# Decoder kernel, second layer: transposed keys from unsplit weights, low halves without GpSimd, padding mask by an identity product

## The chip, the cores and the metric

One Trainium2 chip. The same program runs on 8 cores, each on one batch entry of 128 tokens and 512 features. The metric is the device time in microseconds of the slowest core. Engines are named TensorE (PE in the rows), VectorE (DVE), ScalarE (ACT), GpSimd (POOL) and SP, the queue that issues the DMAs.

## The reference

Six layers in a row, each on a layer norm of the running x and added to it: self attention on weights stored as 4-bit codes with scales, cross attention (the second layer, called CROSS0 in the kernel), a two-of-eight expert layer, a narrow self attention, a second cross attention (CROSS1), and a linear layer with adapters. The second layer computes, in short, for 32 heads of 128:

```python
x = _rmsnorm(hidden_states, ln_weight)
h_q = (x @ w_q.T).reshape(b, lq, H, DH)
h_k = (key_value_states @ w_k.T).reshape(b, lk, H, DH)
h_v = (key_value_states @ w_v.T).reshape(b, lk, H, DH)
score = jnp.einsum('bqhd,bkhd->bhqk', h_q, h_k) + position_bias[None]
score = jnp.where(m, score, -jnp.inf)
score = jnp.where(m, jax.nn.softmax(score, axis=-1), 0.0)
attn = jnp.einsum('bhqk,bkhd->bqhd', score, h_v)
return hidden_states + attn.reshape(b, lq, H * DH) @ w_out.T
```

It has four weights of 4096 by 512 in float32, 8.4 MB each; `key_value_states` is the context, the same for all steps.

## The kernel before

**Blocks.** All weights come as blocks of 512 by 512 numbers (1.05 MB), in one order written in `block_order` and `step_blocks`. A cross attention has 8 steps of 4 heads. In steps 2 to 6 of the second layer step s has the blocks q (queries of s), k (keys of s+1), o (output of s-2) and v (values of s+1). k0 and v0 are projected in the last steps of the first layer, k1 just ahead of the second.

**The stream of weights** (`WeightStream`). SP loads block n in two halves (`load`, L199) into one of 5 raw slots, number n modulo 5; it issues in order, and the load of block n waits until block n-5 has left that slot. A product is made in three parts of the fast float32 format: input high by weight high, input low by weight high, input high by weight low (`product`, L126). So each block outside the first layer is split: ScalarE writes the rounded high part, one instruction per half block (`high`, L229). The low part is the difference: GpSimd makes tiles 0 and 1, one instruction each (`low_gpsimd`, L237), VectorE tiles 2 and 3 in one instruction (`low_vector`, L247). The split block has 5 slots of its own, freed when TensorE has used the block. A raw slot is free when the low parts are made. `split_end` says how far ahead of a task ScalarE, VectorE and GpSimd split: in the second layer up to five blocks behind it.

**A step on TensorE** (`attention`, from L759): the keys of the step are turned (four transposes of `k_tok`), then come the products of q, k and the first eight of o, the turns of the last step's probabilities and of the queries, the last four products of o, the attention product (`attend`, L719), the scores (L705) and the products of v. Each engine has its own program, written in order by hand, and waits on counting semaphores.

**Keys before.** The product of k (L132, L137) leaves keys by token in a bank `proj0` or `proj1`; ScalarE copies them into `k_tok` (L906); TensorE turns them into `turn1` (L569); VectorE copies that into `kT_step` (`keys_of_step`, L1265), which the scores read.

**ScalarE in a step** (from L967): reads the queries into `q_tok`, makes high halves up to the k block ahead, reads the keys, makes the high halves of the o block ahead, copies the turned probabilities (`probs_back`, L911), copies the queries (L947), high half, attention output (L929), high half, exponentials (L920), two high halves.

**VectorE in a step** (`cross_attention_step`): copies the keys, scales the probabilities (L1238), three low halves (L247), adds the bias to the scores (L1219) and takes the maxima (L1222), the low half of the attention output (L1203), copies the values (L1313), one more low half. Behind it stand in step 2 the low half of some small weights (L1303) and in step 3 the choice of an adapter (L1318 to L1322).

**Mask.** GpSimd adds the padding mask to the position bias of each step (`mask_heads`, L1479) ahead of VectorE's sum.

## Time and profile before

| | us |
|---|---|
| median of 3 runs | 430.31 (427.24 to 430.39) |
| profiled execution, its own time | 431.3 |
| span of its slowest core (4) | 429.7 |
| spans of all cores | 419.3 to 429.7 |
| TensorE busy | 394.4 (92%) |
| VectorE busy | 295.6 (69%) |
| ScalarE busy | 241.5 (56%) |
| GpSimd busy | 214.9 (50%) |

All times in rows are microseconds from the start of the slowest core's span. The second layer lasts from about 142 to 277. A float32 product shows as two matmul records, one of the fast format as one. In rows of the chain of waits records don't overlap, so four products of 512 columns read 0.94; in the rows in order of time the same records overlap, and a group's length is from its first start to its last end. PEclk, or the clock, is the granted TensorE clock as a share of full speed: 0.50 is the lower of its two levels (1.2 and 2.4 GHz).

### The profile page before, as it was taken

The numbers are of one execution on the slowest core, as the hardware profiler recorded it, in microseconds if no ns is written. First come the engines' busy times: TensorE is split into PE (matmuls) and PEld (weight loads), VectorE is DVE, ScalarE is ACT, GpSimd is POOL, SyncE is SP. The second block draws the span as 40 slices with busy tenths as digits, with TensorE's granted clock in tenths as the row PEclk, the third lists the DMA queues.
The fourth block names the chain that finished last, engine by engine and source line by source line (L and its number), as shares of the span: only waits on it lengthen the run. The fifth ranks groups of instructions, "written<-read, shape, count | busy, mean of one in ns | idle before, by whom it ended". The sixth has DMA issues, their size and how long they took to land.

```text
span 429.7 us, 6373 instructions; the slowest of 8 cores (419.3 to 429.7 us)
## 1 busy us (share of the span) xinstructions
PE 394.4 (92%) x1686; PEld 286.2 (67%) x1686; DVE 295.6 (69%) x409; ACT 241.5 (56%) x541; POOL 214.9 (50%) x151
## 2 busy tenths in 40 slices
PE   2899999999999597999699999898999989999996
PEld 2355554555566376878588887676678777888764
DVE  2688565765544988999998979555794457668733
ACT  4013433344666676986777778256562366778630
POOL 0012111110436799999989988444800186555401
PEclk9899999999999988999888888778887788889999
DMA  6989886554887999989999998754465048893000
GB/s 198 283 252 249 186 275 193 193 173 135 238 252 230 259 306 278 339 230 249 336 301 307 301 254 256 211 149 87 109 202 140 3 138 191 260 212 83 0 2 24
DMA packets 26738, 86.82 MB, mean 202 GB/s; under 512 B 4128, under 2 KB 4896, under 8 KB 26704
## 3 DMA queue, kind: packets, MB, share of 16 engines
q1 hardware_dynamic: 26704, 86.42, 70.6%
q8 instruction: 15, 0.25, 0.2%
q14 instruction: 19, 0.16, 0.1%
HBM read 86.14 MB, written 0.26 MB: 201 GB/s over the span
## 4 chain that ended last, share of the span: by engine, by line
PE 70%; DVE 15%; issue 6%; DMA 4%; SPq 1%; ACT 1%; POOL 1%; DVEq 0%; ACTq 0%; POOLq 0%
PE proj_bank L132 13%; PE proj_bank L137 7%; PE y_bank L132 7%; PE proj_bank L148 6%; PE y_bank L148 6%; PE score_bank L705 5%; DVE weights_split L247 5%; PE y_bank L137 4%; PE turn_bank L569 4%; DMA weights_raw<-weights_k 4%; PE outT_bank L727 3%; PE probsT_bank L569 3%; PE outT_bank L719 2%; PE outT_bank L724 2%; PE proj_bank L564 2%
## 5 line engine op out<-in xcount | busy, mean ns | idle before, releaser
L237 POOL TENSOR_TENSOR weights_split<-weights_raw,weights_split 128x512 fp32r<-128x512 f32 x114 | 178.1, 1591 | 55.2 <-ACT weights_split L229 55.2
L229 ACT ACTIVATE weights_split<-weights_raw 128x1024 fp32r<-128x1024 f32 x114 | 115.7, 1052 | 26.0 <-PE y_bank L137 12.0
L247 DVE TENSOR_TENSOR weights_split<-weights_raw,weights_split 128x1024 fp32r<-128x1024 f32 x57 | 106.6, 1886 | 12.7 <-ACT weights_split L229 10.7
L1474 POOL TENSOR_TENSOR q_tok<-direct,crossed 128x512 f32<-128x512 f32 x9 | 12.3, 1370 | 72.2 <-DVE crossed L1180 71.7
L132 PE MATMUL proj_bank<-weights_split,contextT 128*128 128x512 f32 x160 | 45.0, 423 | 3.0 <-DVE weights_split L247 3.0
L148 PE MATMUL y_bank<-weights_raw,v_step 128*128 128x512 f32 x88 | 45.0, 610 | 0.0
L132 PE MATMUL proj_bank<-weights_split,xT 128*128 128x512 f32 x144 | 40.9, 430 | 1.7 <-DVE weights_split L247 1.5
L132 PE MATMUL y_bank<-weights_split,outT 128*128 128x512 f32 x144 | 39.2, 418 | 0.3 <-ACT outT L929 0.2
L132 PEld LDWEIGHTS proj_bank<-weights_split,contextT 128*128 128x128 f32 x160 | 31.5, 202 | 10.6 <-issue 4.5
L920 ACT ACTIVATE probs<-score_bank,neg_max 128x128 f32<-128x128 f32 x74 | 26.2, 368 | 14.9 <-DVE neg_max L1222 14.9
L132 PEld LDWEIGHTS y_bank<-weights_split,outT 128*128 128x128 f32 x144 | 29.2, 205 | 7.3 <-issue 1.2
L132 PEld LDWEIGHTS proj_bank<-weights_split,xT 128*128 128x128 f32 x144 | 28.2, 207 | 7.5 <-issue 2.7
L148 PE MATMUL proj_bank<-weights_raw,v_step 128*128 128x512 f32 x64 | 32.6, 591 | 0.0
L1222 DVE TENSOR_REDUCE neg_max<-score_bank 128x4 f32<-128x512 f32 (+1 forms) x19 | 12.8, 676 | 28.5 <-PE score_bank L705 26.1
L911 ACT ACTIVATE probsT<-probsT_bank 128x512 f32<-128x512 f32 (+1 forms) x24 | 13.9, 579 | 32.5 <-PE probsT_bank L569 32.2
L1492 POOL TENSOR_TENSOR factor<-var_eps,minus_half 128x1 f32<-128x1 f32 x5 | 2.8, 551 | 53.3 <-DVE var_eps L1153 53.1
L564 PE MATMUL proj_bank<-scales,row_choice 128*128 128x512 f32 x33 | 19.3, 586 | 10.4 <-DVE scales L1338 7.6
L1101 DVE SCALAR_TENSOR_TENSOR weights_raw<-weights_raw,proj_bank 128x512 f32<-128x512 int32 x33 | 22.6, 684 | 8.2 <-DMA weights_raw<-weights_q 4.0
L1101 DVE SCALAR_TENSOR_TENSOR weights_raw<-weights_raw,turn_bank 128x512 f32<-128x512 int32 x33 | 22.6, 684 | 5.7 <-PE turn_bank L564 5.5
L564 PE MATMUL turn_bank<-scales,row_choice 128*128 128x512 f32 x33 | 24.2, 735 | 0.1
L137 PE MATMUL proj_bank<-weights_split,contextT 128*128 128x512 f32 x80 | 24.1, 427 | 0.0
L137 PE MATMUL y_bank<-weights_split,outT 128*128 128x512 f32 x72 | 23.8, 458 | 0.0
(215 smaller groups left out, 687.7 us busy)
## 6 DMA issues: line engine op xcount, KB each, us to landing
weights_raw<-weights_q SPq DMA_DIRECT2D x50, 512.0 KB, 7.7
weights_raw<-weights_o SPq DMA_DIRECT2D x50, 512.0 KB, 7.1
weights_raw<-weights_k SPq DMA_DIRECT2D x24, 512.0 KB, 8.3
weights_raw<-weights_v SPq DMA_DIRECT2D x24, 512.0 KB, 8.5
head_mask<-in_position_bias SPq DMA_DIRECT2D x8, 256.0 KB, 7.9
weights_raw<-weights_moe_a SPq DMA_DIRECT2D x2, 512.0 KB, 6.5
weights_raw<-weights_moe_b SPq DMA_DIRECT2D x2, 512.0 KB, 7.2
weights_raw<-weights_ffn_w SPq DMA_DIRECT2D x2, 512.0 KB, 5.9
```

Source lines behind the costliest of these rows:

```text
L132: pe.matmul(out, stationary(HI, kt), moving(part, kt), start=first and kt == 0 and part == HI, stop=False, skip_group_check=True)
L137: done = pe.matmul(out, stationary(LO, kt), moving(HI, kt), start=False, stop=last and kt == KT - 1, skip_group_check=True)
L148: done = pe.matmul(out, stationary(kt), moving(kt), start=first and kt == 0, stop=last and kt == KT - 1, skip_group_check=True)
L229: act.activation(self.split_tiles(n, HI, half * h, half * (h + 1)), self.raw_tiles(n, half * h, half * (h + 1)), ACT.Copy).then_inc(self.h ...
L237: pool.tensor_tensor(self.split_tiles(n, LO, t, t + 1), self.raw_tiles(n, t, t + 1), as_f32(self.split_tiles(n, HI, t, t + 1)), ALU.subtra ...
L247: dve.tensor_tensor(self.split_tiles(n, LO, a, KT), self.raw_tiles(n, a, KT), as_f32(self.split_tiles(n, HI, a, KT)), ALU.subtract).then_i ...
L564: pe.matmul(bcast_bank(r), row_choice[:, row:row + 1].broadcast_to([128, 128]), scales[:, r // SCALE_ROWS, :], start=True, stop=True).then ...
L569: last = pe.transpose(bank[:, h * 128:(h + 1) * 128], tok[:, h * 128:(h + 1) * 128], ident[:])
L705: last = pe.matmul(bank[:, h * 128:(h + 1) * 128], qT[:, h, :], keys, start=not masks, stop=True, skip_group_check=True)
L911: act.activation(probsT[:, cols_of(heads)], turned_probs(layer, s, part)[0][:, cols_of(heads)], ACT.Copy)\
L920: last = act.activation(probs_slot(layer, s)[:, h * S:(h + 1) * S], src[:, h * S:(h + 1) * S], ACT.Exp, bias=neg_max[:, slot(layer, s), h: ...
L1101: dve.scalar_tensor_tensor(raw, raw.bitcast(I32), 8.0, bcast_bank(r), ALU.subtract, ALU.mult)\
```

## The change

Three things, all in the second layer.

Keys: the k blocks are not split. TensorE takes their raw weights as stationary operand, 128 by 128 for each head and each quarter of the features, and the raw transposed context as moving operand, so that the keys come out transposed: 16 float32 products of 128 columns. k0 lands in `proj0`, all other key blocks in `turn1`. VectorE copies from there into `kT_step`. ScalarE's read, the turn and `k_tok`'s use for keys go; the context now stays in `k_tok` for the whole layer. The raw slot of a k block is free when TensorE has used the block, as for the coded blocks of the first layer.

Low halves: GpSimd makes none for the second layer (`pool_tiles` is 0). VectorE makes all of q, v and o, in two instructions per block. TensorE waits for a block's halves one at a time.

Mask: the sum of GpSimd goes. TensorE adds the mask into the score bank as a product with the identity, ahead of the scores.

```diff
@@ -105,14 +105,29 @@
     return KT * len([m for m in CODE_NUMBER if m <= n + BCAST_AHEAD])
 
 
+def unsplit(n):
+
+    return n in CODE_NUMBER or ORDER[n][:2] == (CROSS0, "k")
+
+
 def pool_tiles(n):
 
-    return 0 if n in CODE_NUMBER else 2
+    return 0 if unsplit(n) or ORDER[n][0] == CROSS0 else 2
 
 
 POOL_TILES = [(n, t) for n in range(BLOCKS) for t in range(pool_tiles(n))]
 POOL_LOW_BEFORE = [sum(pool_tiles(m) for m in range(n)) for n in range(BLOCKS + 1)]
-SPLIT_BEFORE = [sum(m not in CODE_NUMBER for m in range(n)) for n in range(BLOCKS + 1)]
+
+
+def vector_parts(n):
+
+    half = KT // 2
+    return [(max(pool_tiles(n), half * h), half * (h + 1)) for h in range(2)
+            if not unsplit(n) and pool_tiles(n) < half * (h + 1)]
+
+
+DVE_LOW_BEFORE = [sum(len(vector_parts(m)) for m in range(n)) for n in range(BLOCKS + 1)]
+SPLIT_BEFORE = [sum(not unsplit(m) for m in range(n)) for n in range(BLOCKS + 1)]
 
 
 def as_f32(ap):
@@ -203,13 +218,13 @@
             for half in range(2):
                 a, z = KT // 2 * half, KT // 2 * (half + 1)
                 old = n - RAW_SLOTS
-                if old in CODE_NUMBER:
+                if old >= 0 and unsplit(old):
                     sp.wait_ge(self.used, old + 1)
                 elif old >= 0:
                     if pool_tiles(old) > a:
                         sp.wait_ge(self.pool_low, POOL_LOW_BEFORE[old] + min(pool_tiles(old), z))
                     if pool_tiles(old) < z:
-                        sp.wait_ge(self.dve_low, SPLIT_BEFORE[old] + 1)
+                        sp.wait_ge(self.dve_low, self.vector_done(old, half))
                 to = self.raw_tiles(n, a, z)
                 if n in CODE_NUMBER:
                     to = to.bitcast(I32)
@@ -240,16 +255,25 @@
     def low_vector(self, dve, end):
 
         for n in self._take("dve", end):
-            if n in CODE_NUMBER:
-                continue
-            a = pool_tiles(n)
-            dve.wait_ge(self.high_done, 2 * SPLIT_BEFORE[n] + 2)
-            dve.tensor_tensor(self.split_tiles(n, LO, a, KT), self.raw_tiles(n, a, KT),
-                              as_f32(self.split_tiles(n, HI, a, KT)), ALU.subtract).then_inc(self.dve_low, 1)
+            for a, z in vector_parts(n):
+                dve.wait_ge(self.high_done, 2 * SPLIT_BEFORE[n] + z // 2)
+                dve.tensor_tensor(self.split_tiles(n, LO, a, z), self.raw_tiles(n, a, z),
+                                  as_f32(self.split_tiles(n, HI, a, z)), ALU.subtract).then_inc(self.dve_low, 1)
+
+    def vector_done(self, n, half):
+
+        return DVE_LOW_BEFORE[n + 1] - (half == 0 and len(vector_parts(n)) == 2)
+
+    def wait_half_ready(self, pe, n, half):
+        a, z = KT // 2 * half, KT // 2 * (half + 1)
+        if pool_tiles(n) > a:
+            pe.wait_ge(self.pool_low, POOL_LOW_BEFORE[n] + min(pool_tiles(n), z))
+        if pool_tiles(n) < z:
+            pe.wait_ge(self.dve_low, self.vector_done(n, half))
 
     def wait_ready(self, pe, n):
-        pe.wait_ge(self.pool_low, POOL_LOW_BEFORE[n + 1])
-        pe.wait_ge(self.dve_low, SPLIT_BEFORE[n + 1])
+        for half in range(2):
+            self.wait_half_ready(pe, n, half)
 
     def wait_dequantized(self, pe, n, t):
         pe.wait_ge(self.dequantized, KT * CODE_NUMBER[n] + t + 1)
@@ -447,14 +472,17 @@
             if layer == SELFATT:
                 return score0 if (kind, i) == ("v", 0) else y_bank
             if layer == CROSS0:
-                return (proj0, proj1)[[t for t in tasks if t[0] == CROSS0].index(task) % 2]
+                return {"q": proj0, "k": proj0 if i == 0 else turn1, "v": proj1}[kind]
             return proj1 if kind in "kv" and task != (CROSS1, "v", 1) else (proj0, proj1)[i % 2 if kind == "q" else 0]
         read_count, seen = {}, {"act": 0, "dve": 0}
-        for task in tasks:
+        for task in [t for t in tasks if t[:2] != (CROSS0, "k")]:
             seen[reader(task)] += len(query_parts(task[0], task[2])) if task[1] == "q" else 1
             read_count[task] = seen[reader(task)]
 
         def wait_read(eng, task):
+            if task[:2] == (CROSS0, "k"):
+                eng.wait_ge(k_ready, K_TURNS[task])
+                return
             eng.wait_ge(act_read if reader(task) == "act" else dve_read, read_count[task])
 
         def bank_before(task):
@@ -533,7 +565,8 @@
             load(2 * RAW_SLOTS + 1)
             for to, name in rows:
                 sp.dma_start(to[:], a[name].partition_broadcast(128)).then_inc(rows_loaded, 16)
-            sp.dma_start(masked_scores[:], a["contextT"]).then_inc(context_loaded, 16)
+            sp.wait_ge(k_turned, K_TURNED[SELFATT, "k", 1])
+            sp.dma_start(k_tok[:], a["contextT"]).then_inc(context_loaded, 16)
             sp.dma_start(small_raw[:], a["small"]).then_inc(small_loaded, 16)
             for s in range(STEPS):
                 load(NUMBER[CROSS0, "v", s])
@@ -622,9 +655,21 @@
                     product_f32(pe, bank_of(task), lambda kt: xT_whole[:, kt, :], lambda kt: stream.raw_tiles(n, kt, kt + 1),
                                 True, True, each_code, between).then_inc(used, 1)
                     return
-                stream.wait_ready(pe, n)
                 if task == (CROSS0, "k", 0):
                     pe.wait_ge(context_ready, 1)
+                if task[:2] == (CROSS0, "k"):
+                    bank = bank_of(task)
+                    for half in range(2):
+                        stream.wait_loaded(pe, n, half)
+                    if n < CODE_END:
+                        for kt in range(KT):
+                            broadcast_between(n, kt)
+                    for h in range(G):
+                        for kt in range(KT):
+                            done = pe.matmul(bank[:, h * S:(h + 1) * S], stream.raw_tiles(n, kt, kt + 1)[:, h * HD:(h + 1) * HD],
+                                             contextT_whole[:, kt, :], start=kt == 0, stop=kt == KT - 1, skip_group_check=True)
+                    done.then_inc(used, 1)
+                    return
                 if task == (CROSS0, "v", 0):
                     pe.wait_ge(stream.dequantized, KT * len(CODE_NUMBER))
                 src = contextT if kind in "kv" and layer in (CROSS0, CROSS1) else xT
@@ -684,8 +732,12 @@
                         pe.wait_ge(causal_ready, 2)
                     if layer == NARROW and s <= 1:
                         pe.wait_ge(kv1_ready, 3 + s)
-                    pe.matmul(bank, identR[:], causal4[:].rearrange("p h k -> p (h k)"), start=True, stop=False,
-                              skip_group_check=True)
+                    if (layer, s) == (CROSS0, 0):
+                        pe.wait_ge(mask_ready, 1)
+                    for part, heads in parts(layer, s):
+                        added = pad_add[:].unsqueeze(1).broadcast_to([128, len(heads), S]) if layer == CROSS0 else causal4[:]
+                        pe.matmul(heads4(score_bank(layer, s, part))[:, heads.start:heads.stop], identR[:], added,
+                                  start=True, stop=False, skip_group_check=True)
                 if layer == NARROW:
                     t, half = s // 2, s % 2
                     pe.matmul(bank, qT[:, t, :], kT_heads[:, G * half:G * (half + 1), :].rearrange("p h k -> p (h k)"),
@@ -758,8 +810,6 @@
 
             def attention(layer):
                 for s in range(STEPS + 2):
-                    if layer == CROSS0 and 1 <= s < STEPS:
-                        turn_k((layer, "k", s))
                     for task in step_blocks(layer, s):
                         if task[1] == "o":
                             output(layer, s - 2, lambda: turn_on_the_way(layer, s))
@@ -972,7 +1021,7 @@
                     late = [last] if last in ((SELFATT, "k", 1), (SELFATT, "v", 1), (CROSS0, "v", s + 1), (CROSS1, "v", 1)) else []
                     for task in step_blocks(layer, s):
                         if task[1] != "o" and task not in late:
-                            if reader(task) == "act":
+                            if reader(task) == "act" and task[:2] != (CROSS0, "k"):
                                 read_task(task)
                             if task == (CROSS0, "k", 2):
                                 probs_back(layer, 0)
@@ -1215,7 +1262,7 @@
                     scores = heads4(score_bank(layer, s, part))[:, some]
                     if layer == CROSS0:
                         masked = heads4(masked_scores[:])[:, some]
-                        dve.wait_ge(head_mask_ready, s + 1)
+                        dve.wait_ge(head_bias_loaded[s % 3], 16 * (s // 3 + 1))
                         dve.tensor_tensor(masked, scores, head_mask[:, s % 3, some], ALU.add).then_inc(biased, 1)
                         dve.wait_ge(biased, at(layer, s, part) - STEPS)
                         scores = masked
@@ -1261,8 +1308,8 @@
 
             def keys_of_step(s):
 
-                dve.wait_ge(k_turned, K_TURNS[CROSS0, "k", s])
-                dve.tensor_copy(kT_step[:].rearrange("p h k -> p (h k)"), turn1).then_inc(k_ready, 1)
+                dve.wait_ge(used, NUMBER[CROSS0, "k", s] + 1)
+                dve.tensor_copy(kT_step[:].rearrange("p h k -> p (h k)"), bank_of((CROSS0, "k", s))).then_inc(k_ready, 1)
 
             def cross_attention_step(layer, s):
                 if 0 < s < STEPS and layer == CROSS0:
@@ -1473,13 +1520,6 @@
                 pool.wait_ge(dve_read, read_count[task])
                 pool.tensor_tensor(to[:], direct[:], crossed[:], ALU.add).then_inc(rotated, 1)
 
-            def mask_heads(s):
-
-                pool.wait_ge(head_bias_loaded[s % 3], 16 * (s // 3 + 1))
-                pool.tensor_tensor(head_mask[:, s % 3], head_mask[:, s % 3],
-                                   pad_add[:].unsqueeze(1).broadcast_to([128, G, S]), ALU.add)\
-                    .then_inc(head_mask_ready, 1)
-
             def norm(number):
 
                 if number == NORM_OF[SELFATT]:
@@ -1515,20 +1555,16 @@
                     low(task)
                 if s == 6:
                     pool.wait_ge(context_high, 1)
-                    pool.tensor_tensor(contextT[:, LO].rearrange("p k t -> p (k t)"), masked_scores[:],
+                    pool.tensor_tensor(contextT[:, LO].rearrange("p k t -> p (k t)"), k_tok[:],
                                        as_f32(contextT[:, HI].rearrange("p k t -> p (k t)")), ALU.subtract)\
                         .then_inc(context_ready, 1)
             low((CROSS0, "v", 0))
             norm(NORM_OF[CROSS0])
             low((SELFATT, "o", STEPS - 1), hold=2)
-            pool.wait_ge(mask_ready, 1)
-            mask_heads(0)
             low((CROSS0, "k", 1))
             for s in range(STEPS + 1):
                 for task in step_blocks(CROSS0, s):
                     low(task)
-                if s + 1 < STEPS:
-                    mask_heads(s + 1)
```

SP around the load of the o block of step 3, before. The names are the slot array `weights_raw` and the block's kind; in brackets the semaphores that an issue waits for.

```order
L216 DMA weights_raw<-weights_v 128x1024 [waits tile_low_gpsimd]
L216 DMA weights_raw<-weights_v 128x1024 [waits block_low_vector]
L216 DMA weights_raw<-weights_q 128x1024 [waits tile_low_gpsimd]
L216 DMA weights_raw<-weights_q 128x1024 [waits block_low_vector]
L216 DMA weights_raw<-weights_k 128x1024 [waits tile_low_gpsimd]
L216 DMA weights_raw<-weights_k 128x1024 [waits block_low_vector]
L216 DMA weights_raw<-weights_o 128x1024 [waits tile_low_gpsimd]
L216 DMA weights_raw<-weights_o 128x1024 [waits block_low_vector]
```

The same place in the change, with the bias load and the next v behind it:

```order
L231 DMA weights_raw<-weights_v 128x1024 [waits block_low_vector] x2
L231 DMA weights_raw<-weights_q 128x1024 [waits block_low_vector] x2
L231 DMA weights_raw<-weights_k 128x1024 [waits block_low_vector] x2
L231 DMA weights_raw<-weights_o 128x1024 [waits block_used] x2
L575 DMA head_mask<-in_position_bias 128x512 [waits scores_masked]
```

The o block's load now waits for TensorE's use of the k block five ahead of it.

ScalarE in step 2, before, from the read of the queries to the copies of probabilities and queries (`block_loadedX_Y` is half Y of raw slot X):

```order
L904 ACTIVATE q_tok<-proj_bank,factor 128x512 [waits block_used,factor_ready]
L229 ACTIVATE weights_split<-weights_raw 128x1024 [waits block_used,block_loaded3_0]
L229 ACTIVATE weights_split<-weights_raw 128x1024 [waits block_loaded3_1]
L906 ACTIVATE k_tok<-proj_bank 128x512 [waits block_used]
L229 ACTIVATE weights_split<-weights_raw 128x1024 [waits block_used,block_loaded4_0]
L229 ACTIVATE weights_split<-weights_raw 128x1024 [waits block_loaded4_1]
L911 ACTIVATE probsT<-probsT_bank 128x512 [waits probs_turned]
L947 ACTIVATE qT<-turn_bank 128x512 [waits q_turned]
```

The same place in the change:

```order
L953 ACTIVATE q_tok<-proj_bank,factor 128x512 [waits block_used,factor_ready]
L244 ACTIVATE weights_split<-weights_raw 128x1024 [waits block_used,block_loaded4_0]
L244 ACTIVATE weights_split<-weights_raw 128x1024 [waits block_loaded4_1]
L960 ACTIVATE probsT<-probsT_bank 128x512 [waits probs_turned]
L996 ACTIVATE qT<-turn_bank 128x512 [waits q_turned]
```

The high halves of a k block and the read of keys are gone; those of the o block (slot 4) still stand ahead of the copy of the probabilities.

TensorE in step 2 of the change, from the q block's end to the o block (before, eight and four products of 512 columns stood in the place of the sixteen):

```order
L152 MATMUL proj_bank<-weights_split,xT 128x512 x4
L669 MATMUL turn_bank<-k_tok,weights_raw 128x128 [waits kT_ready,block_loaded4_0,block_loaded4_1]
L669 MATMUL turn_bank<-k_tok,weights_raw 128x128 x15
L147 MATMUL y_bank<-weights_split,outT 128x512 [waits block_low_vector,outT_high]
L147 MATMUL y_bank<-weights_split,outT 128x512 x3
```

The key block waits for `kT_ready`, VectorE's copy of the keys of this step out of the same bank.

## Rows read from the trace of the kernel before

**Rows 1.** Spans and granted TensorE clock of two cores.

```profile
core 0: 421.5 us, clock 0.968
...
core 4: 429.7 us, clock 0.906
```

**Rows 2.** Windows over the second layer: busy time, clock, DMA share, GB/s.

```profile
231.00:247.00 16.00, 16.00 (x76) 13.79 (x75) 13.63 (x13) 12.32 (x21) 15.59 (x11) 0.81 0.99 300
...
sum 126.00, PE 113.89 PEld 95.86 DVE 113.41 ACT 93.16 POOL 118.55; mean PE 12.65 PEld 10.65 DVE 12.60 ACT 10.35 POOL 13.17
...
213.00:214.00 1.00, 1.00 (x4) 0.88 (x4) 1.00 (x2) 0.74 (x2) 1.00 (x1) 0.50 1.02 328
```

**Rows 3.** Chain of waits from 160 to 250: start, us, what.

```profile
164.96 2.05 PE outT_bank L719 x8
167.01 1.31 PE score_bank L705 x8
...
174.33 1.88 PE proj_bank L132 x8
176.20 0.94 PE proj_bank L137 x4
177.14 1.86 PE y_bank L132 x8
...
179.87 0.93 PE y_bank L137 x4
180.81 0.89 PE outT_bank L719 x8
181.70 0.89 PE score_bank L705 x8
...
213.42 1.71 PE y_bank L137 x4
...
248.29 1.07 PE score_bank L705 x8
```

**Rows 4.** TensorE in order of time, at two of its waits (idle time in brackets).

```profile
149.16 2.49 PE L132 MATMUL proj_bank<-weights_split,contextT 128*128 128x512 f32 x8 [3.00 <-DVE weights_split L247]
...
211.79 0.77 PE L569 MATMUL probsT_bank<-ident,probs 128*128 128x128 f32 x4 [3.61 <-DVE probs L1238]
```

**Rows 5.** VectorE in order of time: start, us, operation, count.

```profile
116.94 1.22 DVE L247 TENSOR_TENSOR weights_split<-weights_raw,weights_split 128x1024 fp32r<-128x1024 f32 x1
...
186.10 2.28 DVE L1303 TENSOR_TENSOR small_w<-small_raw,small_w 128x1248 fp32r<-128x1248 f32 x1
...
206.27 1.15 DVE L1319 TENSOR_TENSOR begun<-batch_number,starts_f 128x4 f32<-128x4 f32 x1
...
236.91 1.31 DVE L247 TENSOR_TENSOR weights_split<-weights_raw,weights_split 128x1024 fp32r<-128x1024 f32 x1
...
241.07 6.76 DVE L247 TENSOR_TENSOR weights_split<-weights_raw,weights_split 128x1024 fp32r<-128x1024 f32 x3
```

**Rows 6.** GpSimd's low halves, from the page: busy us, mean ns.

```profile
L237 POOL TENSOR_TENSOR weights_split<-weights_raw,weights_split 128x512 fp32r<-128x512 f32 x114 | 178.1, 1591 | 55.2 <-ACT weights_split L229 55.2
```

**Rows 7.** ScalarE in order of time, end of step 3.

```profile
191.98 2.00 ACT L229 ACTIVATE weights_split<-weights_raw 128x1024 fp32r<-128x1024 f32 x2
194.46 0.60 ACT L911 ACTIVATE probsT<-probsT_bank 128x512 f32<-128x512 f32 x1 [0.48 <-PE probsT_bank L569]
```

**Rows 8.** SP's issues of weight loads: start, us in the queue.

```profile
97.94 0.80 SPq L216 DMA_DIRECT2D weights_raw<-weights_k  x2
104.72 0.80 SPq L216 DMA_DIRECT2D weights_raw<-weights_o  x2
...
182.40 0.80 SPq L216 DMA_DIRECT2D weights_raw<-weights_o  x2
```

**Rows 9.** Landing of the second halves of the loads issued at 97.94 and 104.72.

```profile
weights_raw<-weights_k SPq DMA_DIRECT2D x1, 512.0 KB, 4.8
...
weights_raw<-weights_o SPq DMA_DIRECT2D x1, 512.0 KB, 6.8
```

29 lines of the change are left out of this document (17 added, 12 removed).

## The prediction

> **What bounds the kernel now.** I read the spans of the cores first: the profiled execution took 431.3 us, the slowest core's span is 429.7, and core 0 runs the same program in 421.5 at a granted clock of 0.968 against 0.906 [rows 1]. So 8.2 us is what the clock alone is worth. The median of the runs shown, 430.31, lies 1.0 under the profiled execution. Sums below are made on 431.3 and brought to the median at the end.
>
> Then the windows over the second layer [rows 2]. In 126 us TensorE is busy 113.9, VectorE 113.4, GpSimd 118.6, and the DMA share is near 1. Nothing there is idle for long, so an edit pays or costs by the wait it makes or removes, not by busy time.
>
> Then the chain of waits [rows 3]. From the score product of step 1 (167.01) to that of step 6 (248.29) are 81.3 us for five steps, 16.3 each. A step is: a key block 1.88+0.94, the first two thirds of an output block 1.86, two turns, the last third 0.93, the attention product 0.89, the scores 0.89, then value and query blocks like the key's. TensorE mostly runs through; once it waits 3.61 us for VectorE [rows 4].
>
> **The change, part by part.**
>
> TensorE, per step: 12 products of 512 columns (2.82) and a turn of keys (0.44) go. In their place stand 16 unsplit products of 128 columns. They have the form of the scores, four of which take 0.89 [rows 3], so 16 take 3.55. The mask product is one of 512 columns, 0.23 (a twelfth of 2.82). Net +0.5 us a step at full clock.
>
> GpSimd: its low halves and the mask addition leave the second layer. VectorE takes all low halves of q, v and o: six half blocks a step where there were four. A half took 6.76/3=2.25 us beside a busy GpSimd, 1.31 where GpSimd had just paused and 1.22 beside an idle one [rows 5]. So this part of VectorE's step goes from between 8.1 and 9.0 to 7.3 us. GpSimd's own piece, half as large, takes 1.59 [rows 6], so nothing that left it was cheap there. Upper bound of a VectorE half: 2.25; lower: 1.22; I take 1.2, as GpSimd is idle.
> By the Trainium skill (GPSIMD Engine Reference, Engine selection) an elementwise operation on a tile belongs on VectorE, since GpSimd is about 2x slower with two inputs. By that rule alone the change is a gain; it is the first rival below.
>
> ScalarE: two halves of 1.05 and the read of the keys go. But its order stays: the high halves of the output block of the next step stand ahead of the copy of turned probabilities [rows 7], and that is where I expect the loss.
>
> **The held slot.** Raw weights have 5 slots. Before, the load of block n+5 waits until block n is split, long ahead of its use: the load of the next output block was issued at 182.40 [rows 8], for ScalarE's highs at 191.98 [rows 7]. Now a key block frees its slot only when TensorE has used it. Order is q, k, o, v; five behind k is the o of the next step. So its load is issued when k's last product ends. ScalarE then waits for both halves of that o, makes the second high half, and only then copies the turned probabilities, for which the attention product waits. This closes a ring:
>
> - SP wakes: 0.1.
> - Landing of both halves. From first issue (97.94) to the second landing is 0.4+4.8=5.2 us for a key block on an empty queue; at 104.72 it is 0.4+6.8=7.2 [rows 8, 9]. As the queue will be empty again, I take 5.5, nearer the first; ends 5.0, a little under the faster of the two, and 7.2.
> - Second high half 1.05, copy of the probabilities 0.60, three handovers, 0.07 each as an estimate, 0.2 [rows 7].
> - Attention 0.89, mask 0.23, scores 0.89, value block 2.82.
> - VectorE: copy of v 0.68, two low halves 2.4 (there was one, now two), copy of the keys 0.68 out of the bank that the next key block needs, handovers 0.24: 4.0. This is a new wait: keys now lie in one bank for all steps, and VectorE's copy must be done before TensorE writes it. The query block (2.82) runs beneath it, so it costs 1.2.
> - Key block 3.55.
>
> Sum 19.8. Beneath the load TensorE has the output block and the two turns, 1.86+0.87+0.93=3.66, and then idles some 3.8 us. After the 3.61 us wait the granted clock stood at 0.50 (1.2 GHz) [rows 2], and four products took 1.71 instead of 0.93 [rows 3]: about 3.2 us at half speed, 1.6 lost. After an earlier, shorter idle the attention product took 2.05 and the scores 1.31 [rows 3], 1.6 lost too. I add 1.6 (ends 0.8 and 2.4). A round: 21.4.
>
> By the Trainium skill (DMA: Bandwidth & Descriptors, Anatomy of one DMA) a transfer costs about 2.0 us and its bytes at 436 GB/s, fitted on another issuing path than this one: for the 1.05 MB of a block 4.4 us. The rows are slower, 5.2 to 7.2. By the page's figure each round would be 1.1 shorter, the whole 5.5 less.
>
> The ring binds in steps 2 to 6: five output or following blocks wait for k3 to k7. Five rounds are 107. In the first the copy of keys is not behind two halves: -1.0. Behind the value copy stand also the low half of the small weights (2.28 beside GpSimd, I take 1.4) and the choice of the adapter (four tiny operations, 1.15 each for the large ones [rows 5], I take 1.0): +2.4. So 108.5 against 81.3: **+27**.
>
> Entry of the layer: k0 is longer by 3.55-2.82=0.7, and its four scale broadcasts now stand ahead of all its products and wait for two of VectorE's dequantizings, an estimated 1.2: +1.9; against it the 3.00 us wait for a low half ahead of the second value block [rows 4] mostly goes, and the bank wait of the second step's keys eats most of that. Net 0, ends -3 and +2. After step 6: TensorE ran there at 0.81 (1.07 for scores of 0.89 [rows 3]); with idle time before it I expect a better clock there, and VectorE is faster: -3. The clock may stay better in the later layers: -2.5. Both together are bounded by 0 and the 8.2 of rows 1. The contexts now come through the key buffer, loaded in the first layer's middle, before their use: hidden.
>
> Sum: 27-3-2.5=+21.5 on 431.3, 452.8; on the median **452 us**.
>
> **Rivals.**
>
> *First: the relief wins (the other side).* If the output block's load still came in time, the second layer would lose its TensorE idle time, 126.0-113.9=12.1 [rows 2], and the 3.2 us of half clock. It would pay 0.5x7, 2.1 at k0 and k1, and six bank waits of 1.0 to 1.2: -15.3+12=-3.5, so 427. For it speaks the queue, full now, which would have blocks to spare. Against it: the order leaves SP no way to issue that load early. It decides where the landing stays under 3.66-1.05-0.6-0.3=1.7 us, and no block lands in that. Chance 0.08.
>
> *Second: only the bank wait counts.* If ScalarE found the block landed, but VectorE's lows were later than I take, gains and costs cancel: five steps at 16.3, 431. Against it the same landing. Chance 0.06.
>
> *Third: GpSimd's absence does not speed VectorE.* If the 2.25 came from DMA writes or ScalarE, six halves are 13.5 us; the rest of its work is 5.6 (13.63 busy from 231 to 247 [rows 2], less halves of 6.76 and 1.31), so VectorE needs 19.1 a step: +2.8 in six steps, 448, without any ring. Against it the 1.22 and 1.31, with loads running. Chance 0.06.
>
> **How the numbers follow.** The ring has 0.80. Its own range: every short end (landing 5.0, half-clock loss 0.8, clock relief whole, entry -3) gives 436; long ends (landing 7.2, adapter 3.9, no relief) give 466 and won't all meet. I give 434 to 464. A measurement of this kernel can tell about 1% from no change: faster by more 0.08, within 0.06, slower 0.86.
>
> **What would show it.** In the changed profile, steps 2 to 6 last some 21 us from scores to scores. The attention product or the copy of probabilities ahead of it waits, through ScalarE's high half, for the load of weights_o, once a step, with TensorE idle 3 to 5 us. SP waits for TensorE's key product. The granted clock shows 0.5 behind each idle. DMA share falls from near 1 to about 0.75. VectorE's halves take about 1.2. The forecast is wrong if steps take 16 us or less, if output loads land before ScalarE asks, or if VectorE's halves stay at 2.2.

## The result, and the profile after

The changed kernel takes 482.59 us (480.9 to 484.9), the kernel before 429.72 on the same chip: a ratio of 1.1232, with a 95% interval of 1.1188 to 1.1276. I had said 452, 434 to 464. The direction and the place are as forecast; the size is not. Some executions of every kernel run longer, with a lower clock on the cores of one die: ratios with an interval, and times of "runs compared", leave them out, but for four kernels, those beside 432.34 for the kernel before, no execution of the latter was free of it, so medians stand there without an interval. The spans of the cores, as in [rows 1]:

```profile
core 0: 468.0 us, clock 0.930
core 1: 483.3 us, clock 0.916
```

Cut at the same events, core 1 after stands against core 4 before like this (from VectorE's sum into the stream that ends a layer, to the scores of step 1, and so on):

| us | before | after | predicted change |
|---|---|---|---|
| up to the sum that ends the first layer | 137.2 | 139.4 | none |
| entry, to the scores of step 1 | 29.6 | 36.8 | 0 |
| five rounds, scores of step 1 to those of step 6 | 81.3 | 127.8 | +27 |
| to the sum that ends the second layer | 29.9 | 31.5 | -3 |
| later layers | 151.7 | 147.8 | -2.5 |

The medians over the eight cores are 28.4, 82.0 and 29.9 before, 36.7, 120.6 and 31.5 after for the middle three. The windows over the rounds, which answer to [rows 2] (columns as there):

```profile
176.00:304.00 128.00, 90.36 (x468) 78.00 (x467) 62.85 (x78) 53.84 (x96) 2.49 (x2) 0.85 0.57 193
188.00:189.00 1.00, 1.00 (x6) 1.00 (x6) 1.00 (x2) 0.00 (x0) 0.00 (x0) 0.50 0.00 0
202.00:203.00 1.00, 1.00 (x6) 1.00 (x6) 0.00 (x0) 0.83 (x1) 0.00 (x0) 0.50 1.03 414
```

TensorE is idle for 38 of 128 us, the DMA share has fallen to 0.57. The forecast had five rounds of some 21 us and a share of 0.75; they last 27.0, 28.1, 26.9, 22.4 and 23.4 (TensorE's score products start at 176.19, 203.22, 231.28, 258.20, 280.58 and 304.00). The clock is at its lower level at two places of the first round, 188 and 202. The chain of waits over the first round, with two later landings (start, us, what), beside [rows 3]:

```profile
186.33 5.45 PE turn_bank L669 x32
...
191.85 0.33 SPq L231
...
192.27 6.91 DMA weights_raw<-weights_o
...
200.22 0.59 ACT probsT L960
...
200.95 2.04 PE outT_bank L771 x8
...
203.42 1.71 PE score_bank L757 x8
205.13 2.79 PE proj_bank L147 x8
207.92 0.95 PE proj_bank L152 x4
...
209.57 1.45 DVE small_w L1350
211.02 2.27 DVE weights_split L260 x2
213.29 0.61 DVE kT_step L1312
...
214.25 5.27 PE turn_bank L669 x32
...
246.06 8.09 DMA weights_raw<-weights_o
...
271.99 4.75 DMA weights_raw<-weights_o
```

It is the predicted ring, link by link: the key block's last product, SP, the landing of the output block, ScalarE's copy, attention, scores, values, VectorE, the next key block. TensorE in order of time on the same core shows its waits in brackets, as [rows 4]:

```profile
149.95 3.75 PE L147 MATMUL proj_bank<-weights_split,xT 128*128 128x512 f32 x8 [5.94 <-DVE kT_step L1312]
...
167.18 6.54 PE L669 MATMUL turn_bank<-k_tok,weights_raw 128*128 128x128 f32 x32 [4.40 <-DVE kT_step L1312]
...
186.33 5.44 PE L669 MATMUL turn_bank<-k_tok,weights_raw 128*128 128x128 f32 x32 [3.53 <-DVE kT_step L1312]
...
200.95 2.04 PE L771 MATMUL outT_bank<-probsT,v_step 128*128 128x128 f32 x8 [5.51 <-ACT probsT L960]
```

The last wait is the ring's. The three above it are another one, for the copy of the keys; behind each TensorE works partly or wholly at half clock (a key block reads 3.81 in the last three rounds, a first query block 2.08 in a run below). VectorE, in answer to [rows 5], shows that its halves are quick and why its copy is late:

```profile
161.59 4.62 DVE L260 TENSOR_TENSOR weights_split<-weights_raw,weights_split 128x1024 fp32r<-128x1024 f32 x4
166.13 0.69 DVE L1312 COPY kT_step<-turn_bank 128x512 f32<-128x512 f32 x1
...
181.21 1.23 DVE L260 TENSOR_TENSOR weights_split<-weights_raw,weights_split 128x1024 fp32r<-128x1024 f32 x1 [1.07 <-ACT weights_split L244]
182.95 1.23 DVE L260 TENSOR_TENSOR weights_split<-weights_raw,weights_split 128x1024 fp32r<-128x1024 f32 x1 [0.52 <-ACT weights_split L244]
184.10 0.68 DVE L1250 TENSOR_TENSOR outT<-outT_bank,outT 128x512 fp32r<-128x512 f32 x1
184.70 0.68 DVE L1360 COPY v_step<-proj_bank 128x512 f32<-128x512 f32 x1
185.29 0.68 DVE L1312 COPY kT_step<-turn_bank 128x512 f32<-128x512 f32 x1
```

A half takes 1.2 us. But the copy at 166.13 stands behind four halves, and that at 185.29 behind halves whose raw weights came late. ScalarE's greatest wait in total and SP's, from the view of waits by engine (us in total, times, longest):

```profile
ACT weights_split L244 <- DMA weights_raw<-weights_o: 46.1, 8, 13.5
```

```profile
SPq L222 <- PE turn_bank L669: 106.8, 7, 22.1
```

SP stands still 106.8 us for the key products, so a queue that was full runs dry.

### The profile page after: what moved, and what is told of

It reads as the page before. It is cut to its first block, busy times and chain, and to the rows that moved or that the text cites. A ratio compares the mean times of both kernels' runs of the same rounds, so it can differ in the third digit from the quotient of the medians.

```text
span 483.3 us, 6470 instructions; the slowest of 8 cores (464.9 to 483.3 us)
## 1 busy us (share of the span) xinstructions
PE 404.4 (84%) x1823; PEld 297.7 (62%) x1823; DVE 278.3 (58%) x425; ACT 222.4 (46%) x517; POOL 93.9 (19%) x79
## 4 chain that ended last, share of the span: by engine, by line
PE 60%; DVE 13%; DMA 12%; issue 7%; ACT 5%; SPq 1%; DVEq 0%; ACTq 0%; POOL 0%; POOLq 0%
DMA weights_raw<-weights_o 8%; PE proj_bank L147 7%; PE turn_bank L669 7%; PE y_bank L163 6%; DVE weights_split L260 5%; PE proj_bank L163 5%; PE score_bank L757 4%; PE y_bank L147 4%; PE proj_bank L152 3%; DMA weights_raw<-weights_k 3%; PE outT_bank L779 3%; PE y_bank L152 3%; ACT weights_split L244 2%; PE outT_bank L771 2%; PE turn_bank L602 2%
## 5 line engine op out<-in xcount | busy, mean ns | idle before, releaser
L244 ACT ACTIVATE weights_split<-weights_raw 128x1024 fp32r<-128x1024 f32 x98 | 100.4, 1054 | 80.5 <-DMA weights_raw<-weights_o 46.1
L260 DVE TENSOR_TENSOR weights_split<-weights_raw,weights_split 128x1024 fp32r<-128x1024 f32 x73 | 102.7, 1432 | 55.7 <-ACT weights_split L244 53.7
L252 POOL TENSOR_TENSOR weights_split<-weights_raw,weights_split 128x512 fp32r<-128x512 f32 x50 | 71.8, 1458 | 202.1 <-ACT weights_split L244 202.0
L669 PE MATMUL turn_bank<-k_tok,weights_raw 128*128 128x128 f32 x224 | 33.1, 318 | 15.6 <-DVE kT_step L1312 15.6
L669 PEld LDWEIGHTS turn_bank<-k_tok,weights_raw 128*128 128x128 f32 x224 | 32.1, 232 | 18.4 <-issue 18.4
L147 PE MATMUL y_bank<-weights_split,outT 128*128 128x512 f32 x144 | 39.1, 416 | 0.2 <-ACT outT L978 0.2
L147 PEld LDWEIGHTS proj_bank<-weights_split,xT 128*128 128x128 f32 x144 | 28.4, 204 | 13.8 <-issue 8.1
L771 PE MATMUL outT_bank<-probsT,v_step 128*128 128x128 f32 x60 | 13.3, 390 | 26.8 <-ACT probsT L960 26.8
L147 PEld LDWEIGHTS y_bank<-weights_split,outT 128*128 128x128 f32 x144 | 28.0, 199 | 7.1 <-issue 0.9
L771 PEld LDWEIGHTS outT_bank<-probsT,v_step 128*128 128x128 f32 x60 | 11.8, 287 | 29.4 <-issue 29.1
L1269 DVE TENSOR_REDUCE neg_max<-score_bank 128x4 f32<-128x512 f32 (+1 forms) x19 | 12.8, 675 | 28.2 <-PE score_bank L757 26.8
L147 PE MATMUL proj_bank<-weights_split,contextT 128*128 128x512 f32 x96 | 28.4, 443 | 0.0
## 6 DMA issues: line engine op xcount, KB each, us to landing
weights_raw<-weights_moe_b SPq DMA_DIRECT2D x2, 512.0 KB, 11.2
```

The lines of the kernel that those rows point to most:

```text
L147: pe.matmul(out, stationary(HI, kt), moving(part, kt), start=first and kt == 0 and part == HI, stop=False, skip_group_check=True)
L244: act.activation(self.split_tiles(n, HI, half * h, half * (h + 1)), self.raw_tiles(n, half * h, half * (h + 1)), ACT.Copy).then_inc(self.h ...
L252: pool.tensor_tensor(self.split_tiles(n, LO, t, t + 1), self.raw_tiles(n, t, t + 1), as_f32(self.split_tiles(n, HI, t, t + 1)), ALU.subtra ...
L260: dve.tensor_tensor(self.split_tiles(n, LO, a, z), self.raw_tiles(n, a, z), as_f32(self.split_tiles(n, HI, a, z)), ALU.subtract).then_inc( ...
L669: done = pe.matmul(bank[:, h * S:(h + 1) * S], stream.raw_tiles(n, kt, kt + 1)[:, h * HD:(h + 1) * HD], contextT_whole[:, kt, :], start=kt ...
L771: last = pe.matmul(bank[:, h * 128:(h + 1) * 128], v_step[:, s % 2, h * 128:(h + 1) * 128], turned[:, h * 128:(h + 1) * 128], start=True, ...
```

## The experiments

Ratios are to the kernel before in runs on the same chip. The kernel before is not equally fast on all of them: 427.2 on one, where its clock is 0.96 to 0.97 on nearly all cores, 430.0 and 431.5 on two where many cores stand at 0.91. So a difference of 1% between ratios from two chips shows little, and I give stages too. The entry is the stretch from the sum that ends the first layer to the scores of step 1.

**Open the ring.** Two blocks exchange raw slots, so that no output block stands behind a key block:

```diff
-        return self.raw[:, n % RAW_SLOTS, a * TILE:z * TILE]
+        return self.raw[:, RAW_SLOT[n], a * TILE:z * TILE]
...
+        elif n - 5 in held:
+            slots.append(slots[n - 4])
+        elif n - 6 in held:
+            slots.append(slots[n - 6])
...
-                old = n - RAW_SLOTS
+                old = RAW_OLD[n]
```

> The changed kernel, but the raw slots of two blocks are exchanged each step: the output block of step s+1 takes the slot of the output block four blocks before it, which is free early, and the block behind it takes the slot that the key block holds. Ring theory (steps 2 to 6 wait for the output block's load, which waits for TensorE's use of the key block): TensorE no longer waits 3.3 to 6.7 us ahead of the attention product, from scores to scores a step takes 17.5 to 18 us instead of 24.7, the slowest core comes to about 455, 25 to 30 below the changed kernel. Bank theory (the step is set by VectorE's copy of the keys out of the one bank, through which TensorE loses its clock): only the load's wait is hidden, the bank wait grows, steps stay over 22 us and the time over 475. Price theory (the unsplit key products themselves, and VectorE's halves, are what costs): no change beyond 5 us.

Measured: 439.7 and 440.9 us in the two runs compared, 1.0195 (1.0132 to 1.0258). Rounds take 16.3 to 19.6 us, 86 to 89 in all, against 114 to 128. That is 42 us less in time, where the ring theory expected 25 to 30. The rounds are the 17.5 us that it gave, which alone makes 34; its total was set too low. TensorE on core 4 (columns as above):

```profile
200.46 5.44 PE L690 MATMUL turn_bank<-k_tok,weights_raw 128*128 128x128 f32 x32 [2.93 <-DVE kT_step L1333]
219.54 3.81 PE L690 MATMUL turn_bank<-k_tok,weights_raw 128*128 128x128 f32 x32 [2.40 <-DVE kT_step L1333]
...
244.19 1.13 PE L792 MATMUL outT_bank<-probsT,v_step 128*128 128x128 f32 x8 [0.31 <-ACT probsT L981]
```

In the rounds the wait ahead of the attention product is gone but for one of 0.31; that for the keys' copy stays, with one key block at half clock on this core. The bank theory (steps over 22 us) and the price theory (no change) fall.

**The ring alone, in the kernel before.** One condition puts the held slot into it, products and banks unaltered:

```diff
-                if old in CODE_NUMBER:
+                if old in CODE_NUMBER or old >= 0 and ORDER[old][:2] == (CROSS0, "k"):
```

> The kernel before with one line altered: a key block of the second layer keeps its raw slot until TensorE has used the block, as in the change, though it is still split. Products, low halves, mask and banks are all as before. Ring theory: the output block's load is again issued when the key product ends; a round is issue 0.1, landing 6.7, the second high half, copy and handovers 1.9, attention, scores and a turn of keys 2.2, values, queries and keys 8.5, half clock 1.6: 21.0 us, no bank wait in it. Five rounds 105 instead of 82: 22 to 25 us slower than the kernel before, a ratio of 1.05 to 1.06. If the loss needs the unsplit products or the one bank of keys: within 1 per cent of before.

Measured: 459.4 us, 1.0711 (1.0616 to 1.0805); before 430.0. Core 4, the chain and TensorE's waits:

```profile
178.74 0.33 SPq L216
...
179.16 9.10 DMA weights_raw<-weights_o
...
189.30 0.59 ACT probsT L911
```

```profile
190.02 2.04 PE L719 MATMUL outT_bank<-probsT,v_step 128*128 128x128 f32 x8 [7.70 <-ACT probsT L911]
211.93 2.04 PE L719 MATMUL outT_bank<-probsT,v_step 128*128 128x128 f32 x8 [6.03 <-ACT probsT L911]
```

The held slot by itself costs 29 us, a little over its expectation. The landing in its five rounds on core 4 is 9.10, 7.44, 7.24, 6.68 and 6.77, longer than I took.

**The ring alone, in the changed kernel.** Both early copies of keys (below), the slot held:

> The changed kernel with the early copies of the keys (of the next step behind the row maxima, of step 0 ahead of the first values), but the held slot as in the change. It leaves the ring alone, without bank wait and without the entry's wait. The ring as I predicted it for its own terms (19.8 less the 4.0 of VectorE's part, plus the query block's 2.8 that this part covered, plus 1.6 of half clock and 1.2 for the landing as measured): 21.4 us a round, five rounds 107, entry and tail as before: 25 to 29 us above the kernel before, ratio 1.055 to 1.07. If the held slot explains less than half of the 13 per cent: under 1.05.

Measured: 455.5 to 461.7 us in the runs compared, 1.0664 (1.057 to 1.0757), as expected. Nearly the same excess is reached from both kernels.

**The copy of the keys early.** VectorE copies the next step's keys behind the row maxima:

```diff
-                if 0 < s < STEPS and layer == CROSS0:
-                    keys_of_step(s)
...
+                    keys_of_step(1)
...
+                    if layer == CROSS0 and s + 1 < STEPS:
+                        keys_of_step(s + 1)
```

> The changed kernel, but VectorE copies the keys of the next step right behind the row maxima of this one, when the scores have read the old ones, not at the head of the next step behind the value copy and the low halves. Ring theory with a second clock loss: the wait ahead of the key block (4.40, 3.53, 2.67, 2.44, 1.27, 1.30 us in the profile, 11.2 of them in steps 2 to 6) goes, the key block takes 3.8 us instead of 5.3 to 6.6, and the output load is issued so much earlier: 14 us less, 468 (462 to 474). The wait ahead of the attention product stays at 3.3 to 6.7 us. If the load's landing hides the copy: same within 3 us. Bank theory (this copy is what sets the step): most of the loss goes, under 450.

Measured: 465.72 us, 1.0767 (1.0711 to 1.0823): 17 us under the changed kernel, where 14 were expected and 462 to 474 the range. By stages (medians over the cores) the entry shrinks from 36.7 to 30.7, the rounds from 120.6 to 113.0, the stretch behind them from 31.5 to 28.2. On core 7 no key block waits for the copy, and ring waits remain:

```profile
179.23 4.28 PE turn_bank L669 x32
183.58 0.33 SPq L231
...
184.00 7.32 DMA weights_raw<-weights_o
```

Its key blocks all take 4.28 or 4.29 in the chain where core 1's took 3.82 to 5.45. The granted clock over the first of them is 0.81, between the two levels; none takes 5.3 to 6.5, as behind the waits before.

**The keys of step 0 early.**

```diff
+            keys_of_step(0)
             values_of_step(0)
...
-            keys_of_step(0)
```

> The changed kernel, but VectorE copies the keys of step 0 out of their bank as soon as they are made, ahead of the copy of the first values and of what follows. The bank is the one that the first query block needs, for which TensorE waits 5.94 us and then works at half clock. Theory: this wait falls under 1.5 us, the stretch from the norm's sum to the first scores shrinks from 36.7 to about 30, the time by 6 (4 to 8) to about 476. Rival (the query block is late by its own low halves or by the norm): the wait is named to another engine and the time stays within 2 us.

Measured: 473.96 us, 1.0977 (1.0924 to 1.103); 9 us less where 4 to 8 were expected; the entry shrinks from 36.7 to 30.3 (medians over the cores). TensorE's first query block on core 4:

```profile
143.47 2.08 PE L147 MATMUL proj_bank<-weights_split,xT 128*128 128x512 f32 x8 [0.65 <-ACT xT L939]
```

Before the edit it waited 5.94 and took 3.75 on core 1, and 5.92 to 6.46 on the others.

**ScalarE's order.** Its high halves go behind its copies of probabilities and queries; the loads stay late.

```diff
-                            if task != (CROSS0, "q", 1):
+                            if task != (CROSS0, "q", 1) and not (layer == CROSS0 and s >= 2 and task[1] == "k"):
...
+                    if layer == CROSS0 and 2 <= s < STEPS - 1:
+                        high((layer, "k", s + 1))
```

> The changed kernel, but ScalarE makes its high halves up to the next output block behind its copies of the turned probabilities and queries in steps 2 to 6, not ahead of them; loads are issued as in the changed kernel. Ring theory: the load's landing no longer stands ahead of the attention product; a round becomes landing 6.8, two high halves 2.1, a low half 1.2, the output block 2.8, turns and attention about 3, then the value and key blocks up to the use: about 19 us, some 5 less in each of five steps, so about 462 (457 to 470). Bank theory: the copy of the keys comes no earlier, nothing is gained beyond 5 us.

Measured: 1.0811 (1.0744 to 1.0879), 466 and 468 us in the two runs compared: the size expected, by another way. The wait ahead of the attention product is gone, but on core 1 the one for the keys' copy grew:

```profile
210.69 5.77 PE L669 MATMUL turn_bank<-k_tok,weights_raw 128*128 128x128 f32 x32 [6.48 <-DVE kT_step L1316]
...
235.92 6.76 PE L669 MATMUL turn_bank<-k_tok,weights_raw 128*128 128x128 f32 x32 [8.21 <-DVE kT_step L1316]
```

The late landing reaches VectorE's low halves, behind which the copy stands. So part of what the order gives goes back into the bank's wait.

**GpSimd back, and the change repeated.**

```diff
-    return 0 if unsplit(n) or ORDER[n][0] == CROSS0 else 2
+    return 0 if unsplit(n) else 2
```

> The changed kernel, but GpSimd again makes the low halves of tiles 0 and 1 of the query, value and output blocks of the second layer, beside VectorE's tiles 2 and 3. Ring theory: steps 2 to 6 are set by the landing of the output block's load, and the piece of VectorE in the round is as long (value copy, one half at 2.25 instead of two at 1.2, key copy): within 5 us of the changed kernel. Relief theory (that GpSimd is out of the layer is worth much to VectorE in this kernel): over 10 us slower. If GpSimd's absence costs (VectorE's six halves hold up the ring): over 10 us faster.

> The changed kernel once more, unaltered, so that its time stands beside its variants on the chip they run on. All theories: its ratio to the kernel before is within 1 per cent of the first one, 1.1232.

Measured on one chip: 480.4, 1.1222 (1.1139 to 1.1305) with GpSimd, 483.4, 1.1311 (1.1267 to 1.1355) without: within 5 us, as the ring theory has it.

**The copies with the slots open.**

> The changed kernel with the slots exchanged and the next step's keys copied early; the copy of step 0's keys stays where the change has it. Exchanged slots alone measured 1.0195 of the kernel before, all three edits 0.9924: 11.6 us between them. In the profile with exchanged slots alone TensorE waits 1.75, 2.93, 2.40, 1.41 and 1.26 us for the copy, 9.8 in all, with 1.6 lost at half clock, while the memory stream is not yet full. If the bank wait counts: 8 us of the 11.6, ratio about 1.00 (0.995 to 1.005). If what counts is the entry: 1.015 or more.

> The changed kernel with the slots exchanged and step 0's keys copied ahead of the first values; the copies of the other steps stay behind the low halves. If the entry is worth in this kernel what it was alone (the first step's start moved from 36.7 to about 30 us after the norm's sum): 5 to 7 us under the 1.0195 of the exchanged slots, ratio 1.003 to 1.008. If waits for the memory stream take its place in the steps behind it: 1.012 or more.

> The changed kernel with three edits together: the raw slots exchanged (label a_slots, measured at 1.0195 of the kernel before, with steps of 17 to 17.5 us), the next step's keys copied by VectorE right behind the row maxima, and the keys of step 0 copied ahead of the first values. If the three losses add (ring, bank wait with its clock loss, entry), the entry gives 6 to 8 us and the bank wait, of which the exchanged slots left 1 to 3 us a step, some 6 more: 428 to 433, a ratio of 0.99 to 1.005. If the exchanged slots already hide the bank wait: 436 to 438. Nothing left under 440 would say that TensorE's own +0.5 us a step and VectorE's load are the rest.

Measured: slots and copy 432.98 beside 432.34 for the kernel before, 1.001, as expected. Slots and entry 441.23, 1.021, no gain over 1.0195: by the ratio its expectation failed. But the two ratios come from two chips, and by stages (medians over the cores) the entry did shrink, from 36.0 to 30.0, while the rounds grew from 86.3 to 88.3; the whole layer, sum to sum, fell from 152.0 to 146.8. So what this edit is worth with the slots open is not settled. All three edits: 421.5 to 427.6 us in the runs compared, median 423.5, 0.9924 (0.9883 to 0.9966). Its rounds take 76 to 81 us, and the stream is full again over the layer:

```profile
142.00:277.00 135.00, 119.27 (x694) 101.16 (x691) 101.02 (x135) 83.45 (x155) 16.91 (x12) 0.97 0.94 288
```

**The other parts of the change alone, in the kernel before.** GpSimd makes no low halves in the second layer:

```diff
-    return 0 if n in CODE_NUMBER else 2
+    return 0 if n in CODE_NUMBER or ORDER[n][0] == CROSS0 else 2
```

> The kernel before with one part of the change alone: GpSimd makes no low halves in the second layer, VectorE makes all four tiles of each block (eight halves a step, with the key blocks'), in one instruction a block. Relief theory (a half costs VectorE 1.2 us when GpSimd is idle): 9.8 us of halves and 5.6 of other work in a step of 16.3: just room, within 1 per cent of the kernel before or up to 6 us faster, since TensorE's waits for VectorE shrink. If a half stays at 2.25 us: 18 + 5.6 = 23.6 us a step, 45 us slower. If VectorE is full at 15.4 of 16.3 and its order makes TensorE wait: 5 to 15 us slower.

Measured: 422.2 us beside 427.2, 0.989 (0.9843 to 0.9938). VectorE from 175 to 260, its groups before (core 4), then with the edit (core 4 too):

```profile
L247 DVE TENSOR_TENSOR weights_split<-weights_raw,weights_split 128x1024 fp32r<-128x1024 f32 x22 | 46.4, 2145 | 0.1
L1238 DVE TENSOR_TENSOR probs<-probs,inv_sum 128x512 f32<-128x512 f32 x6 | 9.6, 1598 | 1.0 <-DVE inv_sum L1230 0.5
...
L1265 DVE COPY kT_step<-turn_bank 128x512 f32<-128x512 f32 x5 | 3.4, 684 | 0.2 <-DVE adapter_on L1322 0.2
L1219 DVE TENSOR_TENSOR masked_scores<-score_bank,head_mask 128x512 f32<-128x512 f32 x5 | 3.4, 684 | 2.7 <-PE score_bank L705 2.7
```

```profile
L247 DVE TENSOR_TENSOR weights_split<-weights_raw,weights_split 128x2048 fp32r<-128x2048 f32 x20 | 48.2, 2447 | 0.0
...
L1238 DVE TENSOR_TENSOR probs<-probs,inv_sum 128x512 f32<-128x512 f32 x6 | 4.2, 692 | 1.0 <-DVE inv_sum L1230 0.5
L1265 DVE COPY kT_step<-turn_bank 128x512 f32<-128x512 f32 x6 | 4.1, 685 | 0.2 <-DVE adapter_on L1322 0.2
```

Twice the elements cost about the same once GpSimd is out; the scaling of the probabilities falls from 1.60 to 0.69, the copy out of a bank stays at 0.68. The sum L1219, which has two inputs like the scaling but one of them in a bank, takes 0.68 already beside the busy GpSimd.

The mask by a product with the identity, as in the diff of the change, alone; then both together; and the three edits with GpSimd at work:

> The kernel before with one part of the change alone: TensorE adds the padding mask to the scores by a product with the identity, GpSimd's sum of mask and bias goes. All theories of the change put 0.23 us a step on TensorE and nothing else of weight: 0 to 2 us slower. If GpSimd's sum held up the bias or its low halves: up to 3 us faster. More than 1 per cent in either direction would make the mask a cause of its own.

> The kernel before with two parts of the change: GpSimd makes no low halves in the second layer (alone 0.989 of before), and the mask comes by the identity product (alone 426.7 beside 432.3, 0.987). If both relieve VectorE of the same contention with GpSimd, and the memory stream at 14.3 us a step is then the floor: no faster than either alone, 0.985 to 0.992. If they relieve different things: 0.975 to 0.98.

> The changed kernel with all three edits (0.9924 of the kernel before), but GpSimd makes the low halves of tiles 0 and 1 of the query, value and output blocks again. It shows the relief of VectorE where no slot holds up the stream, and what transposed keys are worth beside GpSimd's work. Relief theory: VectorE's halves go back from 1.2 to up to 2.2 us, three a step and the late copies beside them, and the low halves by GpSimd come 1.6 us a tile: 3 to 10 us slower than 0.9924, a ratio of 1.00 to 1.015. If transposed keys alone bring the gain, and GpSimd's place is of no weight: within 1 per cent of 0.9924.

Measured: the mask 426.68 (424.8 to 428.1) beside 432.34 (431.6 to 433.9), 0.987, where I expected 0 to 2 us of loss. On cores 4 to 7, where the clock of both kernels is 0.95 or more, the slowest has a median of 419.4 against 425.1, again 0.987. Both parts: 421.78, 0.9789 (0.9732 to 0.9845). By the ratios, from three chips, they add; by the layer's length, sum to sum (medians over the cores), hardly: 134.2 with either part, 133.0 with both, and 140.3 before, in a run whose clock is mostly 0.91. Which holds is open. The three edits with GpSimd: 429.59 beside 432.34, 0.994: with transposed keys its absence is worth too little to tell.

## Why the prediction was right and wrong

**Right: the ring.** Where it closes, through which links, and that the stream runs dry. The held slot alone measured +29 us in the kernel before and 1.0664 in the changed one, against the predicted 27. As medians over the cores the five rounds last 108.3 us in the one and 108.2 in the other, where the prediction had 108.5. That it is so near is luck: on the slowest core of each, which sets the time, they last 112.5 and 118.4, and the terms inside were off both ways. On core 1 of the changed kernel the terms, read along the chain, are:

| five rounds, us | predicted | measured |
|---|---|---|
| issue and landing of the load | 28.0 | 35.9 |
| second high half, copy of the probabilities, handovers | 9.2 | 8.9 |
| attention, mask, scores, value and query blocks, with the half clock | 46.2 | 49.7 |
| wait for the copy of the keys, with small weights and adapter | 7.3 | 11.2 |
| key block | 17.8 | 22.2 |
| sum | 108.5 | 127.8 |

**Too small: the landing, "I take 5.5".** It was 4.75 to 8.09 us, mean 6.7, behind an issue and handovers of 0.5. It differs by core: a mean of 5.1 on core 3, whose rounds last 116, and of 6.9 on core 2, whose rounds last 127. My 5.5 fits the quick cores, and the time is that of a slow one. Why the cores differ was not tested. By the Trainium skill (DMA: Bandwidth & Descriptors, Anatomy of one DMA) a block would land in an estimated 4.4; the trace disagrees, and more so than the rows before did. The half clock behind this wait was too small as well: in the first round attention product, mask, scores and first value products last from 200.95 to 207.92, 7.0 us, against 3.9 at full clock, 3.1 lost where I took 1.6. Core 0 after shows the other end: behind waits of 3.47 and 3.58 us its attention products read 1.13, at full clock.

**Wrong: the waits for VectorE's copies of the keys, "it costs 1.2" and, at the entry, "Net 0".** This is the step that failed. With these copies early and the ring left in, the time is 455.5 to 461.7 us, inside my range; with them late it is 482.6.

In the rounds I charged 1.2 each, 2.4 more for small weights and adapter, and 1.0 less in the first. The waits are 3.53, 2.67, 2.44, 1.27 and 1.30. The last four are as charged; the first is not, as I took the low halves ahead of the copy as ready, though in step 2 they too wait for a late load. And behind the wait the clock falls a second time in the same round, which had no term at all: key blocks of 5.44 and 5.25 in the first two rounds instead of 3.81.

The entry costs 7 to 8 us, by two such waits, on every core. The key block of step 0 and the first query block use the same bank; I counted the length of k0 and its broadcasts, and not who needs its bank next: 5.94 us of wait and a first query block at half clock. The next key block waits another 4.40 us and then takes 6.54; against that I had set most of the 3.00 us that another wait gives back. Each edit alone shortens the entry by 6 us, both together from 36.7 to 25.9, under the 28.4 of the kernel before. With both the time's excess falls from 12% or 13% to 6.6%, so these waits make up nearly half of the loss.

**Wrong: the relief at the end, "-3" and "-2.5".** The rest of the layer grew by 1.6. The later layers came out 3.9 shorter on core 1, but the median over the cores only fell from 148.1 to 147.2.

**The range.** Its ends do not follow from their own terms: the short ends named there add up to about 440 and not 436, the long ones to about 469 and not 466, with the half clock and the entry at their ends too to about 475. Even that lies under the quickest run, 480.9: no choice inside my bounds reached the measurement.

**Right: VectorE's halves at 1.2** once GpSimd is idle. By the Trainium skill (GPSIMD Engine Reference, Engine selection) the work belongs on VectorE; without GpSimd's halves the kernel before is 1.1% faster, so its rule holds here, but inside the ring it is worth nothing that can be measured.

**The rivals.** The first (427, the relief wins) needed a landing under 1.7 us and none was. What it would have made was tried: with the load in time and the bank waits as they are the kernel measures 1.0195, not the 0.992 of 427 on 430.3. Only with both copies early too, which the rival did not have, does it come to 0.9924; that this is its number is luck. The second falls with the landings, for which ScalarE waits 46.1 us; the third by its own sign, as a half takes 1.2.

**The mask** I costed at +0.23 us a step. Alone it gained 1.3%. So GpSimd's eight sums (1.81 us each before, 14.5 us of its 121.9 busy in 135) were not free; that it is their place in GpSimd's full queue which counts is argued, not shown.

What the transposed keys are worth by themselves: the three edits (0.9924) contain everything that the two other parts together (0.9789) do, and unsplit keys. By these ratios, from two chips, they cost 1.3% even when freed of their waits; by the times, 423.5 against 421.8, 0.4%, and the layer's median length is 133.4 against 133.0. So they bring no gain that shows, and whether they cost anything is not settled.

## What to carry to other kernels

When a change lets a buffer go later or puts several stages into one bank, list for every slot and bank who writes it next and what stands ahead of the releasing instruction in its engine's queue; here three such successors (the output block's load, the next key block, the first query block) cost some 60 us (483.4 to 423.5 on one chip), where arithmetic on TensorE changed by an estimated four. Sum a wait together with the clock behind it, since two waits in a round can cost the clock twice, as in two of the five rounds on core 1. Read the landing on the slowest core. And try each part of a compound change alone: two of these three were gains, 0.9789 together, beneath a loss of 12%.

## What the runs showed of the hardware that I had not expected

GpSimd's work about doubled the time of VectorE's operations with two inputs in SBUF and left those that read a bank alone: 1.60 against 0.69 us, and 0.68 in both cases. And emptying the queue sped a load up by little: a block issued into it landed in 4.75 to 9.10 us in the rings, mean 6.7 in the changed kernel on core 1, where the median in the full stream of the second layer before was 8.6 (issues, KB each, us to landing):

```profile
weights_raw<-weights_o SPq DMA_DIRECT2D x18, 512.0 KB, 8.6
```
